# A transformer layer on eight cores: decay rows in five buffers, an output projection by four token tiles, other orders at three joints

## The diff under test

Each decay row goes from its buffer (five at first, then one) straight to the partitions. The first gates are reordered. Wo, but for its first and last slab, runs four token tiles side by side, chunk by chunk, with two sets of four banks. Transposed rows are evicted ahead of the row sum Y. The tile-wise end of the down product has 30 matmuls per tile where it had 22, and its rows are split 1280, 1280, 768, 768 between VectorE and ScalarE. The stores of the first four rows each wait for a chunk of the down product.

```diff
+OUT_AT = [0, 1280, 2560, 3328, 4096]
...
-    el_p = sb("el_p", [128, 512], F32, P0 + 14336)
+    el_p = ([sb(f"el_p{i}", [128, 512], F32, XT + 32768 + 2048 * i) for i in range(4)]
+            + [sb("el_p4", [128, 512], F32, P0 + 14336)])
...
+    def in_block(i):
+        return NT + 8 <= i < 8 * NG - 8
     def bank_of(i):
-        return i if i < 8 else (i - 8 if i < 12 else i % 2)
+        if i < 12:
+            return i % 8
+        return 4 * (i // 4 % 2) + i % 4 if in_block(i) else i % 2
...
+    def el_row(n):
+        return el_m if n >= 16 else el_p[n % 5 if n < 8 else 4]
...
-            if c % 2 == 1:
+            if c in (2, 3, 5, 7):
                 t.wait_ge(d_c, 48)
-                gsum(4 + c // 2)
+                gsum(4 + (2, 3, 5, 7).index(c))
...
+        def wo_block(i0):
+            for i in range(i0, i0 + 4):
+                if i >= NT + 16:
+                    t.wait_ge(dv_bank, NB + i - NT - 7)
+                elif i % 4 < 2 and i < NT + 12:
+                    t.wait_ge(dv_bank, NB + 7 + i % 4)
+            for c in range(8):
+                if i0 % 8 == 0:
+                    n = i0 + c
+                    t.wait_ge(d_ring[n % RING], 16 * ring_use(n))
+                for i in range(i0, i0 + 4):
+                    mm = dense_mm(i, c, bank_of(i))
+                    if c == 7:
+                        mm.then_inc(pe_dense, 1)
+                    elif i % 8 == 7:
+                        mm.then_inc(pe_w, 1)
         for i in range(NT, 8 * NG):
-            dense(i)
+            if not in_block(i):
+                dense(i)
+            elif i % 4 == 0:
+                wo_block(i)
...
-                if G == 15 and c >= 8:
+                if G == 15 and c >= 7:
...
-            for c in range(8, 11):
+            for c in range(7, 11):
...
         v_evac(3)
+        k_front(5)
         k_gate(4)
-        k_front(5)
         k_gate(5)
+        k_front(6)
         k_norm(4)
-        k_front(6)
+        k_front(7)
         k_gate(6)
         k_norm(5)
-        k_front(7)
         k_gate(7)
...
+            if w >= 60:
+                row_evac(w - 60)
             v.wait_ge(pe_dense, i + 1)
...
             if w >= 56:
-                if w >= 60:
-                    row_evac(w - 60)
...
-            row = el_m if main(i) else el_p
-            if n:
-                a.wait_ge(d_elst, 16 * n)
+            m = n - 5 if n < 8 else (4 if n == 8 else n - 1)
+            if m >= 0 and n != 16:
+                a.wait_ge(d_el[m // 8], 16 * (m % 8 + 1))
...
+            if w >= 60:
+                row_evac(w - 60)
             a.wait_ge(dv_bank, NB + w + 1)
             sums(Y[w % 4][:], junk, w, w % 8, w // 8, ac_sq)
-            if w >= 60:
-                row_evac(w - 60)
...
-            for j in range(2, 4):
-                y_ = yrow[r % 4][:, 1024 * j:1024 * j + 1024]
+            for j in range(2, 4):
+                y_ = yrow[r % 4][:, OUT_AT[j]:OUT_AT[j + 1]]
...
+                        g.wait_ge(pe_wd, 80 + 2 * r + (0, 2, 1, 3).index(j) // 2)
...
-                y.dma_start(out=e_sp[n // 16][n // 8 % 2][tok(k):tok(k) + 1, :],
-                            in_=row[127:128, :]).then_inc(d_elst, 16)
-                y.wait_ge(d_elst, 16 * (n + 1))
                 if n % 8:
                     y.wait_ge(d_el[n // 8], 16 * (n % 8))
...
+                    y.dma_start(out=el[:, n // 16, n // 8 % 2, tok(k), :],
+                                in_=el_row(n)[127:128, :]).then_inc(d_el[n // 8], 16)
```

More of the change, by code:

```diff
@@ L133, in build_program @@
     out = nc.dram_tensor("out", [M, 4096], F32, kind="ExternalOutput").ap()
-    e_sp = dint("e_sp", [2, 2, 8, 512], F32)
     o_sp = dint("o_sp", [7, 2, 128, 4, 512], BF16)
@@ L204, in build_program @@
     maskF = sb("maskF", [128, 384], BF16, WW + 1792)
-    el = sb("el", [128, 2, 2, 4, 8], F32, WW + 3072)
+    el = sb("el", [128, 2, 2, 8, 4], F32, WW + 3072)
     stat = sb("stat", [128, 6, 2, 4], F32, WW + 3584)
@@ L266, in build_program @@
     d_ring = [sem(f"d_ring{i}") for i in range(RING)]
-    d_elst, d_el = sem("d_elst"), [sem(f"d_el{i}") for i in range(4)]
+    d_el = [sem(f"d_el{i}") for i in range(4)]
     d_ost = [sem("d_ost0"), sem("d_ost1")]
@@ L300, in el_before @@
         if tok(i) == 0:
-            return el[:, 0, kv // 4, kv % 4, 7:8]
-        return el[:, 1, kv // 4, kv % 4, tok(i) - 1:tok(i)]
+            return el[:, 0, kv // 4, 7, kv % 4:kv % 4 + 1]
+        return el[:, 1, kv // 4, tok(i) - 1, kv % 4:kv % 4 + 1]
     def pe_program(t):
@@ L330, in dense @@
             elif i >= NT + 2:
-                t.wait_ge(dv_bank, NB + i - NT - 1)
+                t.wait_ge(dv_bank, NB + i - NT - (1 if i >= 8 * NG - 6 or i < NT + 8 else 7))
             elif kind(i - 2) == "Q":
@@ L586, in negmax @@
             v.wait_ge(pe_dense, i + 1)
+            if 5 < i < 8:
+                v.wait_ge(ac_e, EN[i - 2] + 1)
             return v.tensor_reduce(out=stat_of(0, i), in_=heads(bank_of(i)), axis=AX.X, op=ALU.max, negate=True)
@@ L691, in pre_state @@
                 ins = v.scalar_tensor_tensor(out=Ts[:, kc * 4 + h, :], in0=Ts[:, kc * 4 + h, :],
-                                             scalar=el[:, 0, kc, h, tt - 1:tt],
+                                             scalar=el[:, 0, kc, tt - 1, h:h + 1],
                                              in1=ps[:, 6, h * 128:(h + 1) * 128],
@@ L902, in row_evac @@
                               ).then_inc(dv_te, 1)
-        for b in range(2):
-            ins = v.memset(lnp[b][:, :, 6:7], EPS)
-        ins.then_inc(dv_eps, 1)
         for w in range(64):
@@ L917, in dve_program @@
                 v.wait_ge(ac_row, w - 59)
-            v.tensor_tensor(out=Y[w % 4][:], in0=bank(i % 2), in1=xr[w % 2][:],
+            v.tensor_tensor(out=Y[w % 4][:], in0=bank(bank_of(i)), in1=xr[w % 2][:],
                             op=ALU.add).then_inc(dv_bank, 1)
@@ L924, in dve_program @@
                 v.wait_ge(d_ost[1], 16 * 28)
+                v.wait_ge(ac_Sb, 64)
+                for b in range(2):
+                    ins = v.memset(lnp[b][:, :, 6:7], EPS)
+                ins.then_inc(dv_eps, 1)
             if 8 <= w < 28:
@@ L1029, in k_front @@
         def k_front(i):
+            if KN[i] >= 2:
+                a.wait_ge(dv_ko, KN[i] - 1)
             exps(i)
             g = ga[i % 2]
-            if KN[i] >= 2:
-                a.wait_ge(dv_ko, KN[i] - 1)
             a.activation(out=g[:], in_=bank(bank_of(i)), func=AF.Abs).then_inc(ac_step, 1)
@@ L1047, in k_decay @@
                 a.activation(out=eG[:, tok(i), :], in_=G, func=AF.Exp)
-            row = el_m if main(i) else el_p
-            if n:
-                a.wait_ge(d_elst, 16 * n)
-            a.activation(out=row[96:128, :], in_=ps[96:128, i if i < 8 else 3, :],
-                         func=AF.Exp).then_inc(ac_G, 1)
+            m = n - 5 if n < 8 else (4 if n == 8 else n - 1)
+            if m >= 0 and n != 16:
+                a.wait_ge(d_el[m // 8], 16 * (m % 8 + 1))
+            a.activation(out=el_row(n)[96:128, :].rearrange("p (d h) -> p h d", h=4), in_=ps[96:128, i if i < 8 else 3, :]
+                         .rearrange("p (h d) -> p h d", h=4), func=AF.Exp).then_inc(ac_G, 1)
         def o_evac(i):
@@ L1266, in pool_program @@
                 g.wait_ge(pe_D, 8)
+                g.wait_ge(d_el[0], 128)
                 for c in range(4):
@@ L1270, in pool_program @@
                 g.wait_ge(dv_Tp, 16)
-                g.wait_ge(ac_G, 16)
-                g.wait_ge(d_elst, 16 * 16)
+                g.wait_ge(d_el[1], 128)
                 for c in range(4, 8):
@@ L1300, in pool_program @@
                             g.wait_ge(ac_out, 2 * r + j - 1)
-                        g.dma_start(out=out[128 * r:128 * r + 128, 1024 * j:1024 * j + 1024],
-                                    in_=yrow[r][:, 1024 * j:1024 * j + 1024]).then_inc(d_out0, 16)
+                        g.wait_ge(pe_wd, 80 + 2 * r + (0, 2, 1, 3).index(j) // 2)
+                        g.dma_start(out=out[128 * r:128 * r + 128, OUT_AT[j]:OUT_AT[j + 1]],
+                                    in_=yrow[r][:, OUT_AT[j]:OUT_AT[j + 1]]).then_inc(d_out0, 16)
     def sp_program(y):
@@ L1316, in sp_program @@
                 n = KN[k]
-                row = el_m if main(k) else el_p
                 y.wait_ge(ac_G, n + 1)
-                y.dma_start(out=e_sp[n // 16][n // 8 % 2][tok(k):tok(k) + 1, :],
-                            in_=row[127:128, :]).then_inc(d_elst, 16)
-                y.wait_ge(d_elst, 16 * (n + 1))
                 if n % 8:
                     y.wait_ge(d_el[n // 8], 16 * (n % 8))
[L1324 to L1327, removed]
+                with nc.allow_non_contiguous_dma(reason="a row's decays to the partitions"):
+                    y.dma_start(out=el[:, n // 16, n // 8 % 2, tok(k), :],
+                                in_=el_row(n)[127:128, :]).then_inc(d_el[n // 8], 16)
             if kind(i - 4) == "Q":
@@ L1479, in sp_program @@
```

(4 more changed lines are left out.)

## The program it belongs to

```python
q, k, v = x @ Wq, x @ Wk, x @ Wv           # 32 query heads, 8 key heads, D = 128
g  = log_sigmoid(k) / 16                   # decay of the linear attention
S  = S * exp(g_t)[..., None] + softmax(k)_t[..., None] * v_t[..., None, :]
o_lin = softmax(q)_t @ S                   # for every token
y  = sliding_window_attention(rope(q), rope(k), v)   # window of 64
x1 = layernorm(x + bf16(0.5*y + 0.5*o_lin) @ Wo)
h  = silu(x1 @ W_gate) * (x1 @ W_up)       # 4-bit weights, 11008 features
out = layernorm(x1 + h @ W_down)
```

## The kernel as it stood

| | before |
|---|---|
| median of 3 runs | 5221.11 us (lowest 5218.2) |
| profiled execution, its span | 5226.29 us, 5224.8 us |
| cores | 5193.9 to 5224.8 us |
| TensorE busy | 5110.3 us (98%) |
| VectorE, ScalarE busy | 2855.1 us, 884.8 us |
| DMA chunk of Wo, issue to landing | 14.7 us (median) |
| ScalarE in wait for e_sp<-el_p | 38.9 us in 5 waits, from 90 to 320 us |
| TensorE's first matmul of gate and up | at 1632.13 us |

### Profiler output for the unedited kernel

The page is one execution under the profiler, slowest core; times in us unless marked ns, Lnnn a source line. Parts: engine busy times, 40 slices in busy tenths (PEclk is TensorE's granted clock), DMA queues, the critical chain, the costliest instruction groups (busy, mean ns, idle before and its releaser), DMA issues.

```text
span 5224.8 us, 65433 instructions; the slowest of 8 cores (5193.9 to 5224.8 us)
## 1 busy us (share of the span) xinstructions
PE 5110.3 (98%) x24768; PEld 2363.2 (45%) x24768; DVE 2855.1 (55%) x3554; ACT 884.8 (17%) x2631; POOL 242.2 (5%) x340
## 2 busy tenths in 40 slices
PE   7799999999999999999999999999999999999998
PEld 3344544554444444444444444444444444444444
DVE  1344874872204899988899889989882000000001
ACT  1433652651114000000000000000000101120111
POOL 1000000000000000000000000000000000000000
PEclk9999999999999999999999999999999999999999
DMA  9564333356565222222222222222223545594455
GB/s 158 79 101 77 61 72 67 80 137 153 142 159 154 69 95 95 89 94 95 90 94 94 95 88 95 94 95 88 90 77 138 172 158 167 195 294 157 168 172 181
DMA packets 256294, 624.34 MB, mean 119 GB/s; under 512 B 36688, under 2 KB 89552, under 8 KB 249328
## 3 DMA queue, kind: packets, MB, share of 16 engines
q1 hardware_dynamic: 211696, 469.92, 26.6%
q0 software_dynamic: 44288, 150.23, 15.1%
HBM read 591.43 MB, written 153.68 MB: 143 GB/s over the span
## 4 chain that ended last, share of the span: by engine, by line
PE 91%; DMA 6%; issue 1%; ACT 1%; DVE 1%; POOL 0%; another core or an unknown queue 0%; ACTq 0%; DVEq 0%; SPq 0%; POOLq 0%
PE ps L536 46%; PE ps L541 22%; PE ps L323 20%; DMA ring<-wqkv 2%; DMA ring<-wo_t 1%; DMA e_sp<-el_p 1%; DMA first_w<-wqkv 1%; PE ps L313 1%; DMA xr<-x_res 1%; DMA wd<-wd_sp 0%; PE ps L417 0%; DMA el<-e_sp 0%; PE ps L483 0%; PE ps L401 0%; PE ps L398 0%
## 5 line engine op out<-in xcount | busy, mean ns | idle before, releaser
L536 PE MATMUL ps<-x1T,ws 128*128 128x512 bf16 x11008 | 2380.8, 379 | 4.5 <-ACT x1T L1174 4.5
L536 PEld LDWEIGHTS ps<-x1T,ws 128*128 128x128 bf16 x11008 | 1076.9, 98 | 1300.4 <-issue 6.1
L541 PE MATMUL ps<-wd,hb 128*128 128x512 bf16 x5504 | 1188.3, 379 | 3.0 <-DMA wd<-wd_sp 3.0
L541 PEld LDWEIGHTS ps<-wd,hb 128*128 128x128 bf16 x5504 | 538.5, 98 | 652.6 <-issue 3.5
L866 DVE TENSOR_TENSOR ws<-ws,ss 128x2048 bf16<-128x2048 int16 x344 | 765.7, 2287 | 8.8
L323 PE MATMUL ps<-ring,xt 128*128 128x512 bf16 x3072 | 680.1, 380 | 7.5 <-DMA ring<-wqkv 7.5
L1005 DVE TENSOR_TENSOR yrow<-ps,X 128x512 f32<-128x512 f32 x64 | 40.0, 684 | 1101.9 <-PE ps L541 1101.9
L1196 ACT ACTIVATE SG<-ps 128x512 f32<-128x512 f32 x172 | 102.7, 597 | 2251.2 <-PE ps L536 2167.5
L323 PE MATMUL ps<-ring,oT 128*128 128x512 bf16 x2048 | 454.1, 383 | 16.4 <-DMA ring<-wo_t 15.2
L323 PEld LDWEIGHTS ps<-ring,xt 128*128 128x128 bf16 x3072 | 298.0, 98 | 364.1 <-issue 24.4
L857 DVE TENSOR_TENSOR ws<-ws 128x4096 int16<-128x4096 int16 x172 | 386.6, 2288 | 8.8
(11 more groups left out here) (126 smaller groups left out, 2361.0 us busy)
## 6 DMA issues: line engine op xcount, KB each, us to landing
wd<-wd_sp SPq DMA_DIRECT2D x160, 1024.0 KB, 5.9
wd_sp<-wst SPq DMA_DIRECT2D x32, 2752.0 KB, 8.9
ring<-wqkv POOLq DMA_DIRECT2D x120, 512.0 KB, 15.3
pk<-pk_t SPq DMA_DIRECT2D x86, 528.0 KB, 4.8
ring<-wo_t POOLq DMA_DIRECT2D x64, 512.0 KB, 14.7
dpk<-dpk_t SPq DMA_DIRECT2D x32, 744.0 KB, 12.1
h_sp<-hst SPq DMA_DIRECT2D x172, 128.0 KB, 1.7
xr<-x_res SPq DMA_DIRECT2D x64, 256.0 KB, 4.5
```

The lines of the kernel that those rows point to most:

```text
L536: mm = t.matmul(bank(b + mat), ws[f % 4][:, mat * 33 + kt, :], x1T[half][:, kt, :], start=(kt == 0), stop=(kt == 31))
L541: return t.matmul(bank(down_bank(G, tt)), hb_at(kt, kt + 1)[:, 0, tt * 128:(tt + 1) * 128], wd[(11 * G + c) % 4][:, :, kt - CH[c][0], :], ...
```

## On the chip

The edit saved 0.5% of the run time.

Over 24 runs each the medians are 5226.82 us (lowest 5181.32) for the changed kernel and 5225.09 us for the kernel before (lowest 5215.1). Nine times of the changed kernel lie between 5181 and 5192 us around 5186, fourteen of before around 5220: some 34 us less (a ratio of 0.993), where 51 were forecast (5221 to 5170, 0.990). The ratio that is stated with an interval is 0.995 (95%: 0.993 to 0.9969); four further times, of 5208 to 5243 us, count in it.

What follows compares the result with a forecast made beforehand. TensorE, busy in 98% of the span, was taken to bound the kernel, leaving only idle time and half-clock matmuls to win. Terms were summed to 53 us, 5221 becoming 5170; range 5152 to 5192.

Steps and rivals of the forecast that it cites:

- Wo in blocks: Output projection: four tiles side by side stretch the need for weight chunks to 28 us, ending waits and clock loss; 21 us.
- the front: Decay rows at the start: five buffers and one transfer in place of two remove nearly all TensorE stops; 21 us.
- the end: End of the down product: thirty matmuls per tile take 6.5 us, so the last eviction follows directly; 3 us.
- a few microseconds: Front: the part of the 0.90 granted clock from 200 to 250 us that follows the stops.
- the gain would turn into waits for weights: Front: activation and weight loads still fill the queues, so some of the gain becomes weight waits; no separate size.
- four evictions in a burst with two residual tiles: Wo, slower case: bursts hold banks for the next block, 5 us in each of 12, ending near 5230; slower chance 0.02.
- Evicting transposes first: End of Wo: eviction before the row sum cuts the 4.5 us wait and 2.9 us at row transposes; 6 with clock.
- the spread stores: End of the kernel: spreading the stores may save 2 us more.

## Review

### Why the forecast had the direction right and the size too high

**Outright:** the kernel got some 34 us faster because TensorE no longer stops for the decay rows, for the chunks of Wo and for the last evictions. Parts put back in turn give about equal shares of time: 5220 us before; about 5209 (5205 to 5210) with the decay rows, the gates and the new end alone; about 5197 (5191 to 5199) with transposes evicted first as well; about 5186 with Wo in blocks too. The middle two rest on three executions each. By the traces, on the four cores with the longer spans (the longer cores), the shares are 20 us for the front and 2.5 for the end, 9 for the order of eviction and 7 for the blocks. The five buffers, the single transfer and the order of the gates were not put back one by one, so the share of each is not shown.

Of the 17 us that are missing from the 51 forecast, two causes are shown: a slower write of each decay row (9 us of its stretch on longer cores) and a late start of the row norms behind the last block of Wo (2 to 9 us of its stretch). Undoing one of them at a time took only some 3 us each off the time, and both were not undone together. The 5186 us lie within the range of 5152 to 5192, but the sum was too high.

**The front (forecast: five buffers and one transfer win 21 us).** The mechanism held, but neither half of the sum did. The last state sum of the tokens ahead came 30 us earlier on the longer cores (329.7 to 299.4 us). The stops for the gate and the state sums went from 22.1 us to 3.9, and the clock, which I put at "a few microseconds", was most of the rest: the windows of 50 us from 100 to 250 us had a granted clock of 0.93, 0.93 and 0.90 (the lower level, 1.2 GHz, for a part of each: the 10 us from 200 on, in which a stop of 10.5 us ended, had 0.55), an estimated loss of 12 us by the shortfall (0.07, 0.07 and 0.10 of 50 us each), and 1.00, 0.97 and 1.00 after. What I feared, that the gain would turn into waits for weights, did not come (the waits for chunks of the q, k and v weights were 11.1 us after, 12.7 to 15.0 before); the queues were not full from 200 to 250 us, as I had it, for the window of the page before shows a DMA share of 0.18. What took 10 us back (14 on the profiled core) I had not priced, a term put at nothing: the row is written at steps of four floats, in 1.09 us for 0.59, and in the own key tiles ScalarE's chain is what TensorE waits for. Their pitch rose from 8.48 to 9.0 us, and TensorE waited 8 to 11 us for the key transposes' eviction where it had waited 0.3 to 1.4. With the plain write and everything else as changed the pitch was 8.49 us and that wait about 1; with two row buffers and the slow write it stayed at 9.01. So it is the write, not the landing. The net of 20 us (30 less 10; 16 on the profiled core) stands near my 21 by luck, two errors that cancel.

The Trainium skill, SBUF — State Buffer, section "Specifications (TRN2)", says that SBUF has 16-byte lines and wants two or more hits on a line for full bandwidth. A step of four floats is 16 bytes, one hit per line; the traces agree, with 1.09 us against 0.59 for the same 512 elements. No run here tells the step from the second dimension that the write's pattern has with it.

**Wo in blocks (forecast: 21 us).** The step that failed. The chunk waits did vanish (15.2 us on a longer core, 4.3 to 9.7 on the shorter), and up to the first row transpose the blocks are worth 15 us on longer and 5 on shorter cores, by the run with Wo tile by tile. But the last slab took 43.7 us with them and 35 to 37 without on longer cores, so over all of Wo they are worth 7 us there and nothing on the shorter cores, about 11 in the time. I counted the slowest core's waits and clock in full, and put at nothing what the blocks do to the slab that follows them. The way in which I let the time end on the other side, four evictions in a burst with two residual tiles, is what happened, but not as I put it: not 5 us in each block by the banks (TensorE waited 1.3 to 2.8 us for them in all on two cores, and at most 6.4 on any core with the decay rows written plainly, though VectorE waited 72 us for residual tiles where it had waited 9), but once, at the last block. There the burst and the loads of row pieces met, the norm of the first row began 7 us late, and TensorE stood 6.5 us at a row transpose; the granted clock over the last slab was 0.92, where it was 1.00 with Wo tile by tile. With the last block alone by single tiles the waits at the row transposes fell from 8.2 us to 1.8 to 6.0, the last slab from 43 to 44 us to 35 to 41, and the chunk waits stayed away (2.8 us at most).

**Evicting transposes first (forecast: 6 us).** Undersized: by itself, with Wo by tiles, it took the last slab from 43 to 46 us to 35 to 40, and about 12 us off the time. Together with the blocks it shows nothing (43 to 44 us), for the two meet in the same slab. I summed them as if they were apart.

**The end (forecast: 3 us, and 2 for the spread stores).** Held: last matmul to end fell from 15.1 to 12.6 us, with tiles 6.47 us apart and evictions right behind them. For the stores nothing shows, and they were not put back alone: waits for the down product's weights lay between 0 and 7.4 us before and 0.3 and 3.6 after on cores 0 and 1.

**The sum.** On the profiled core 0, against the mean of the longer cores before, the traces show 16 us won in the front, 18 in Wo, 1 in its last slab and 2.5 at the end, 38 in all; the down product took 2 us more, and the span is 37 us shorter. The time fell by 34, for the execution profiled before was itself 5 us above the median of its kind. The down product's waits for weights differ from run to run, and I do not know what sets them. My own terms add up to 53 us, which gives 5168 and not 5170.

### What to carry to other kernels

When a transfer is made simpler by laying data out for it, price the instruction that now writes that layout: half a microsecond on an engine whose chain sets the pitch costs its count times the tiles. Turning a steady stream into bursts frees the engine that produces and moves the wait to whatever was sized for the stream, above all at the last burst, where the next stage starts from its last element. Gains that end in the same wait do not add: look which part of a change starts the chain that another part shortens.

### What the runs showed of the hardware that I had not expected

- An activation of 32 partitions x 512 floats from PSUM takes 0.59 us when it reads and writes plainly and 1.09 us when it writes at steps of 16 bytes (reading one head after another).
- A stop costs more than its length: with the front's stops down from 22.1 to 3.9 us, the last state sum came 30 us earlier, and the granted clock rose from 0.90 to 1.00 in 200 to 250 us. Behind the 6.5 us stop at the row transposes the next eight matmuls took 3.12 us where later ones take 1.89.
- The gap between cores of one chip differs by stage: chunk waits for Wo were 13.6 to 15.2 us on four cores before and 4.3 to 9.7 on the other four, so the median of the slowest core weighs a cut of DMA waits more than the mean core does.
